# The 64 one-hot tiles of a block in three pieces of 16, 24 and 24 in place of four of 16, in a graph-network layer

## The chip, the core and the metric

One core of a Trainium2 chip runs the whole layer. The metric is device time in microseconds of one launch; the median of three runs is shown for the kernel before, and one further execution was profiled.

## What is computed

6250 nodes with 96 features, 206250 edges sorted by destination. Each node is normalised over its features and passed through a ReLU (h). Each edge sends h of its source plus its own 96 attributes to its destination, where the messages are summed. A two-layer network (96 to 192 to 96) follows, and is added to the node.

```python
h = jnp.maximum(_layernorm(x, axis=-1), 0.0)
m = h[src] + edge_attr
aggr = jax.ops.segment_sum(m, dst, num_segments=N_NODES)
hidden = jax.nn.relu(aggr @ W1 + b1)
mlp_out = hidden @ W2 + b2
out = x + (1.0 + eps[0]) * h + mlp_out
```

## The kernel before, in words

The nodes form 49 blocks of 128. Since the edges are sorted by destination, the edges of a block lie in one stretch. The sum over an edge's own attributes is a matmul of edge rows with one-hot rows of the destination (`sum_edges`, L1012). For h of the sources the kernel does not fetch rows in 45 of the blocks; it builds, for the 128 destinations of a block, a count matrix over all source nodes (`adj`), and multiplies it with h, which stays in SBUF (`sum_slots`, L1019). The last four blocks are "gathered" blocks: their edges' h rows are fetched from DRAM and added to the edge rows by indirect DMAs that GpSimd issues (L490), 40 for each gathered block, and their edge sums are attached to blocks 14, 24, 34 and 42 (`ATTACHED`, L36).

The count matrix of a block comes from 64 small matmuls of two one-hot tiles each, one tile pair for two destinations. VectorE makes the tiles with `one_hots` (L560): an `is_equal` of keys with a row of marks, `z` for the high part of the source number (98 columns for each tile) and `lo_hot` for the low part (128 columns). `chunk(b, c)` (L710) makes one piece: a `z` instruction and a `lo_hot` instruction of 16 tiles. TensorE uses them in eight octets of eight tiles (`octet`, L1006). ScalarE copies each octet's result from PSUM into `adj` (`read_octet`, L857).

Every engine has its own list of instructions, written out by hand in a loop over the 45 blocks, and semaphores between them:

- VectorE, block b (L747 to L780): piece 0; in even blocks `pick` (L637), which needs a window of keys that GpSimd has fetched (L461); piece 1; the edge one-hots of block b+1 (`edge_hots`, L699); in blocks 14, 24, 34, 42 the one-hots of the gathered edges (`gathered_hots`, L725); the last addition of block b-4 (`finish`); the join of the two halves of the sums of block b-2 (`next_join`, L735); pieces 2 and 3; in blocks 2 to 10 a part of the residual (L670). A piece waits until TensorE has used the same tiles of the block before (`oct_done`, L713). In blocks 0 and 1 the edge one-hots of the next block stand elsewhere: behind the piece c with b + c = 3 (L777).
- TensorE, block b (L1075 to L1132): octets 0 to 7, and behind each some of the 49 slot matmuls of block b-1. Behind octet 2 (octet 1 in block 0) come the turn of the joined sums of block b-2 (L1026), the edges of an attached gathered block, which wait for all 40 gathers, the edges of block b, and the network of earlier blocks. Octets 0, 2, 4 and 6 wait for a new piece.
- ScalarE, block b (L923 to L950): the eight copies, and behind that of octet 2 (octet 1 in block 0), among others, `next_hots` (L915), which widens the edge one-hots of block b+1 and waits for VectorE's.
- SyncE (L383 to L400): loads the edges of block b as soon as the edge sums of block b-3 are done, which frees the buffer; behind block 5's loads come those of the first gathered block. One queue, in order.
- GpSimd (L482 to L493): 40 gathers for each of the four gathered blocks, 160 in all, one after the other, and one fetch of a key window after every 25/3 gathers; it waits for a gathered block's loads, and the buffer of a gathered block is free for the one after next.

The tiles of `z` and `lo_hot` lie in one buffer for a whole block; a piece is a slice of it.

Of the kernel before, what the change touches and what calls it, by code (L numbers as in the profile page):

```python
# [16 lines left out]
CHUNK = 16  # L17
CHUNKS = TPB // CHUNK
OCT = 8
OCTS = TPB // OCT  # L20
GROUP = 32
# [25 lines left out]
def build(nc, x, src, dst, edge, w1, b1, w2, b2, eps, out):  # L47
# [31 lines left out]
    with ExitStack() as ctx:  # L79
# [23 lines left out]
        z_home = sb("z", [P, CHUNKS, CHUNK, ZW], F16)  # L103
        lo_home = sb("lo_hot", [P, CHUNKS, CHUNK, P], F16)
        z = [z_home[:, k, :, :] for k in range(CHUNKS)]
        lo_hot = [lo_home[:, k, :, :] for k in range(CHUNKS)]
# [16 lines left out]
        steps = lo_home[0:DP + 1, :, :, :].rearrange("p k t n -> p (k t n)").bitcast(I32)[:, 0:DW]  # L123
# [11 lines left out]
        slo = lo_home[0:DP + 1, :, :, :].rearrange("p k t n -> p (k t n)")[:, 0:DK * P].rearrange("p (k n) -> p k n", n=P)  # L135
        SH = PAIRS + 1
        shi = z_home[0:DP + 1, :, :, :].rearrange("p k t n -> p (k t n)")[:, 0:DK * SH].rearrange("p (k n) -> p k n", n=SH)
# [397 lines left out]
        def _(v):  # L535
# [174 lines left out]
            def chunk(b, c):  # L710
                at = TPB * (b % 2) + CHUNK * c
                if b >= 1:
                    v.wait_ge(oct_done, b * OCTS + (2 * c + 2 - OCTS))  # L713
                one_hots(z[c], key2[b // 2 % 2][:, 0, at:at + CHUNK, :], z_marks, CHUNK, ZW)
                one_hots(lo_hot[c], key2[b // 2 % 2][:, 1, at:at + CHUNK, :], iota_z, CHUNK, P).then_inc(z_ready, 1)

# [30 lines left out]
            for b in range(NM):  # L747
# [27 lines left out]
                for c in range(2, CHUNKS):  # L775
                    chunk(b, c)
                    if b + c == CHUNKS - 1:  # L777
                        edge_hots(b + 1)
# [26 lines left out]
            def general_block(b):  # L805
# [3 lines left out]
                with v.Fori(0, passes):  # L809
# [17 lines left out]
                    for c in range(CHUNKS):  # L827
                        one_hots(z[c], key2[0][:, 0, CHUNK * c:CHUNK * (c + 1), :], z_marks, CHUNK, ZW)
                        one_hots(lo_hot[c], key2[0][:, 1, CHUNK * c:CHUNK * (c + 1), :], iota_z, CHUNK, P).then_inc(g_z, 1)
# [154 lines left out]
        def _(pe):  # L984
# [21 lines left out]
            def octet(o):  # L1006
                for t in range(OCT):
                    at = OCT * (o % 2) + t
                    last = nc.tensor.matmul(oct_ps[:, o % 2, P * t:P * t + ZW], lo_hot[o // 2][:, at, :], z[o // 2][:, at, :], start=True, stop=True)  # L1009
# [65 lines left out]
            for b in range(NM):  # L1075
                here, behind = attached(b), attached(b - 1)
                for o in range(OCTS):
                    if o % 2 == 0:
                        pe.wait_ge(z_ready, b * CHUNKS + (o // 2 + 1))
# [76 lines left out]
            def general_block(b):  # L1156
                pe.wait_ge(g_sums, b)
                nc.tensor.matmul(agg_ps[0][:, 0:2 * C], zeros[:, :], hl[:, 0, :], start=True, stop=False, skip_group_check=True)
                with pe.Fori(0, passes):
# [7 lines left out]
                    for o in range(OCTS):  # L1167
                        if o % 2 == 0:
# [37 lines left out]
```

## Time and profile before

| what | value |
|---|---|
| median of the runs | 544.33 us (543.67 to 544.64, 3 runs) |
| profiled execution | 545.28 us |
| its span, first to last instruction | 543.4 us |
| granted TensorE clock, mean over the span | 0.988 |
| busy: TensorE / VectorE / ScalarE / GpSimd | 482.1 / 484.4 / 418.8 / 337.3 us |
| `z` pieces: number, mean | 180, 966 ns |
| `lo_hot` pieces: number, mean | 180, 1216 ns |
| gathers: number, mean | 160, 1866 ns |

The span is shorter than the execution by 1.9 us, what lies around the first and the last instruction. PE is TensorE, PEld its weight loads, DVE VectorE, ACT ScalarE, POOL GpSimd, SP SyncE. A line such as L561 is that of a helper, here of `one_hots`. A number in brackets behind a timeline row is the idle time of that engine just before, and what ended it.

### The profile page before, as it was taken

To read this page: it belongs to the slowest core of one execution; us is meant where nothing else is said; L and a number is where in the kernel's file an instruction comes from. 1 tells how busy PE (TensorE), PEld (TensorE's weight loads), DVE (VectorE), ACT (ScalarE), POOL (GpSimd) and SP (SyncE) were. 2 spreads that over 40 slices of the span, in tenths; PEclk is the share of its full clock that TensorE was granted. 3 is DMA by queue.
4 is the path that set the end of the run, shared out by engine and by line. 5 is a ranking of instruction groups with operands and counts; after the bars stand their busy time and mean duration, and the time that the engine had idled before them with its cause. 6 is when DMAs were issued, how large, how long until landed. Compare 5 with 4: busy or idle time off the path is not lost.

```text
span 543.4 us, 23317 instructions
## 1 busy us (share of the span) xinstructions
PE 482.1 (89%) x9560; PEld 459.4 (85%) x9560; DVE 484.4 (89%) x712; ACT 418.8 (77%) x637; POOL 337.3 (62%) x200
## 2 busy tenths in 40 slices
PE   0415899999999959999999899999998999999995
PEld 0315789999899949999999889999997999999994
DVE  6996999999999967979999888999997889999961
ACT  0798787888888836888888678888885888888771
POOL 1310002888888888888888888888888888700000
PEclk9999999999999979999999999999998999999999
DMA  7789988988888987999888789998986888876000
GB/s 199 243 266 270 265 289 264 270 236 212 242 235 234 251 239 180 275 256 309 222 236 236 181 227 276 291 262 236 241 219 162 205 229 241 210 228 204 7 10 19
DMA packets 99110, 120.56 MB, mean 222 GB/s; under 512 B 71161, under 2 KB 72793, under 8 KB 98871
## 3 DMA queue, kind: packets, MB, share of 16 engines
q1 hardware_dynamic: 74854, 108.13, 64.2%
q0 software_dynamic: 24144, 10.89, 15.9%
q8 instruction: 77, 1.26, 1.0%
q14 instruction: 35, 0.28, 0.2%
HBM read 112.50 MB, written 6.48 MB: 219 GB/s over the span
## 4 chain that ended last, share of the span: by engine, by line
PE 55%; POOL 16%; ACT 7%; issue 7%; SPq 6%; DVE 4%; DMA 4%; DVEq 0%; ACTq 0%; POOLq 0%
PE agg_ps L1021 21%; PE oct_ps L1009 15%; POOL gathered_edges L490 14%; PE agg_ps L1015 12%; PE key_ps L1033 4%; ACT gathered_edges L894 3%; PE mlp_ps L1038 3%; POOL win L461 2%; ACT adj L858 2%; DMA gathered_edges<-h_rows,gather_src 1%; DMA gathered_edges<-in_dst 1%; SPq L351 1%; DVE lo_hot L561 1%; DMA dst<-in_dst 1%; SPq L353 1%
## 5 line engine op out<-in xcount | busy, mean ns | idle before, releaser
L858 ACT ACTIVATE adj<-oct_ps 128x784 f16<-128x784 f32 x360 | 299.3, 865 | 84.9 <-PE oct_ps L1009 80.3
L490 POOL DMA_INDIRECT gathered_edges<-h_rows,gather_src x160 | 298.6, 1866 | 48.8 <-issue 48.8
L1021 PE MATMUL agg_ps<-hl,adj 128*128 128x192 f16 x2205 | 234.4, 247 | 0.9 <-issue 0.6
L561 DVE TENSOR_TENSOR lo_hot<-iota_z,key 128x2048 f16<-128x2048 f16 x180 | 218.9, 1216 | 0.0
L1009 PE MATMUL oct_ps<-z,lo_hot 128*128 128x98 f16 x2880 | 191.7, 209 | 15.4 <-DVE lo_hot L561 7.4
L561 DVE TENSOR_TENSOR z<-z_marks,key 128x1568 f16<-128x1568 f16 x180 | 173.9, 966 | 10.4 <-PE oct_ps L1009 10.4
L1009 PEld LDWEIGHTS oct_ps<-z,lo_hot 128*128 128x128 f16 x2880 | 165.4, 99 | 18.4 <-issue 7.6
L1021 PEld LDWEIGHTS agg_ps<-hl,adj 128*128 128x128 f16 x2205 | 174.4, 98 | 3.5 <-issue 0.9
L1015 PE MATMUL agg_ps<-edges,hot 128*32 128x96 f32 x3600 | 86.6, 251 | 7.8 <-issue 5.3
L1015 PEld LDWEIGHTS agg_ps<-edges,hot 128*32 128x32 f32 x3600 | 76.4, 112 | 14.0 <-issue 6.8
L461 POOL DMA_INDIRECT win<-packed_keys,row_i x23 | 33.1, 1439 | 71.8 <-DMA gathered_edges<-in_edge_attr 60.9
L921 ACT ACTIVATE hot<-hot 128x1280 f32<-128x1280 f16 x44 | 56.2, 1278 | 9.2 <-PE agg_ps L1015 5.8
L561 DVE TENSOR_TENSOR hot<-iota_z,rel 128x1280 f16<-128x1280 f16 x44 | 36.3, 825 | 1.5
L733 DVE TENSOR_REDUCE agg<-agg_ps 128x96 f32<-128x192 f32 x45 | 15.9, 354 | 19.4 <-PE agg_ps L1021 19.0
L1033 PE MATMUL key_ps<-aggT,w_sb 96*96 96x128 f32 x180 | 30.6, 293 | 1.6 <-issue 1.2
L871 ACT ACTIVATE hid<-key_ps,b_sb 96x128 f32<-96x128 f32 x90 | 27.2, 354 | 2.2 <-PE mlp_ps L1038 1.5
L1038 PE MATMUL mlp_ps<-w_sb,hid 97*128 97x96 f32 (+1 forms) x180 | 27.0, 273 | 1.2 <-ACT hid L871 0.7
L1033 PEld LDWEIGHTS key_ps<-aggT,w_sb 96*96 96x96 f32 x180 | 21.3, 165 | 7.5 <-issue 1.4
L1038 PEld LDWEIGHTS mlp_ps<-w_sb,hid 97*128 97x128 f32 (+1 forms) x180 | 24.2, 194 | 1.6 <-ACT hid L871 0.9
L894 ACT ACTIVATE gathered_edges<-x_sb,shift,rstd 128x96 f32<-128x96 f32 x49 | 17.9, 455 | 0.2 <-DVE shift L585 0.2
L1026 PE MATMUL key_ps<-ident,agg 128*96 128x128 f32 x45 | 12.6, 281 | 5.5 <-DVE agg L733 4.4
L723 DVE TENSOR_TENSOR ob<-x_sb,mlp_ps 128x96 f32<-128x96 f32 x45 | 11.1, 247 | 6.8 <-PE mlp_ps L1038 6.8
(126 smaller groups left out, 184.1 us busy)
## 6 DMA issues: line engine op xcount, KB each, us to landing
edges<-in_edge_attr SPq DMA_DIRECT2D x180, 480.0 KB
gathered_edges<-in_edge_attr SPq DMA_DIRECT2D x16, 480.0 KB
dst<-in_dst SPq DMA_DIRECT2D x180, 5.0 KB
gathered_edges<-h_rows,gather_src POOLq DMA_INDIRECT x160
out<-ob SPq DMA_DIRECT2D x45, 48.0 KB
packed_keys<-adj SPq DMA_DIRECT2D x1, 1632.0 KB, 5.9
h_rows<-gathered_edges SPq DMA_DIRECT2D x1, 1200.0 KB, 9.6
h_rows<-gathered_edges SPq DMA_DIRECT2D x1, 1152.0 KB, 8.8
```

Of the source, the lines that this page charges most:

```text
L461: nc.gpsimd.indirect_dma_start(out=to[:, :, :].rearrange("p e two -> p (e two)"), out_offset=None, in_=keys_dram, in_offset=bass.IndirectO ...
L490: nc.gpsimd.indirect_dma_start(out=gathered[k][:, g, t, :], out_offset=None, in_=h_dram, in_offset=bass.IndirectOffsetOnAxis(ap=gather_src ...
L561: return nc.vector.tensor_tensor(out.rearrange("p t (w two) -> p t w two", two=2), marks[0:out.shape[0], 0:width].rearrange("p (o w two) - ...
L858: return nc.scalar.activation(adj[k][:, :, 2 * OCT * o:2 * OCT * (o + 1)].rearrange("p h (t q) -> p t h q", q=2), oct_ps[:, o % 2, :].rear ...
L871: last = nc.scalar.activation(to[0:C, j, :], key_ps[0:C, at + P * j:at + P * (j + 1)], ACT.Relu, bias=b1_sb[:, j:j + 1])
L894: last = nc.scalar.activation(h_sb[:, t, :], x_sb[:, t, :], ACT.Relu, bias=shift[:, t:t + 1], scale=rstd[:, t:t + 1])
L921: nc.scalar.activation(hot[b % 2][:, :, :], hot16[:, :, :], ACT.Copy).then_inc(hot_ready, 1)
L1009: last = nc.tensor.matmul(oct_ps[:, o % 2, P * t:P * t + ZW], lo_hot[o // 2][:, at, :], z[o // 2][:, at, :], start=True, stop=True)
L1015: last = nc.tensor.matmul(sums[GROUP * g:GROUP * (g + 1), :], hots[:, g * GT + t, :], rows[:, g, t, :], start=fresh and t == 0, stop=False ...
L1021: last = nc.tensor.matmul(agg_ps[buf][:, 0:2 * C], adj[buf][:, h, :], hl[:, h, :], start=False, stop=(h == NT - 1), skip_group_check=True)
L1033: last = nc.tensor.matmul(key_ps[0:C, at + P * j:at + P * (j + 1)], w1_sb[:, j, :], turned_sums[:, :], start=True, stop=True)
L1038: last = nc.tensor.matmul(mlp_ps[:, at:at + C], hidden_values[0:C + 1 - j, j, :], w2_sb[0:C + 1 - j, j, :], start=(j == 0), stop=(j == H - 1))
```

## The change

The boundaries of the pieces, in octets, become a table, `CHUNK_OCTS = (0, 2, 5, 8)`: octets 0 and 1, 2 to 4, and 5 to 7, which are 16, 24 and 24 tiles. VectorE makes three pieces per block instead of four. A piece waits until the last of its own octets of the block before is done. TensorE waits for a new piece at octets 0, 2 and 5. The work between pieces keeps its place in the list by piece number: edge one-hots, `finish` and the join still follow piece 1, now 40 tiles into the block and not 32. In block 1 the edge one-hots of block 2 followed piece 2 of four; they now follow piece 2 of three, the last. The buffers stay the same size and are declared without the piece dimension. The general path for other inputs (`general_block`) gets the same pieces.

```diff
-CHUNK = 16
-CHUNKS = TPB // CHUNK
 OCT = 8
 OCTS = TPB // OCT
+CHUNK_OCTS = (0, 2, 5, 8)
+CHUNKS = len(CHUNK_OCTS) - 1
...
-        z_home = sb("z", [P, CHUNKS, CHUNK, ZW], F16)
-        lo_home = sb("lo_hot", [P, CHUNKS, CHUNK, P], F16)
-        z = [z_home[:, k, :, :] for k in range(CHUNKS)]
-        lo_hot = [lo_home[:, k, :, :] for k in range(CHUNKS)]
+        z = sb("z", [P, TPB, ZW], F16)
+        lo_hot = sb("lo_hot", [P, TPB, P], F16)
...
             def chunk(b, c):
-                at = TPB * (b % 2) + CHUNK * c
+                first, last = OCT * CHUNK_OCTS[c], OCT * CHUNK_OCTS[c + 1]
+                at = TPB * (b % 2)
                 if b >= 1:
-                    v.wait_ge(oct_done, b * OCTS + (2 * c + 2 - OCTS))
-                one_hots(z[c], key2[b // 2 % 2][:, 0, at:at + CHUNK, :], z_marks, CHUNK, ZW)
-                one_hots(lo_hot[c], key2[b // 2 % 2][:, 1, at:at + CHUNK, :], iota_z, CHUNK, P).then_inc(z_ready, 1)
+                    v.wait_ge(oct_done, (b - 1) * OCTS + CHUNK_OCTS[c + 1])
+                one_hots(z[:, first:last, :], key2[b // 2 % 2][:, 0, at + first:at + last, :], z_marks, last - first, ZW)
+                one_hots(lo_hot[:, first:last, :], key2[b // 2 % 2][:, 1, at + first:at + last, :], iota_z, last - first, P).then_inc(z_ready, 1)
...
                 for c in range(2, CHUNKS):
                     chunk(b, c)
-                    if b + c == CHUNKS - 1:
+                    if b < 2 and c == 2:
                         edge_hots(b + 1)
...
                 for t in range(OCT):
-                    at = OCT * (o % 2) + t
-                    last = nc.tensor.matmul(oct_ps[:, o % 2, P * t:P * t + ZW], lo_hot[o // 2][:, at, :], z[o // 2][:, at, :], start=True, stop=True)
+                    last = nc.tensor.matmul(oct_ps[:, o % 2, P * t:P * t + ZW], lo_hot[:, OCT * o + t, :], z[:, OCT * o + t, :], start=True, stop=True)
...
-                    if o % 2 == 0:
-                        pe.wait_ge(z_ready, b * CHUNKS + (o // 2 + 1))
+                    if o in CHUNK_OCTS:
+                        pe.wait_ge(z_ready, b * CHUNKS + (CHUNK_OCTS.index(o) + 1))
```

Where it moves work, first on VectorE in block 1 (from its `keep` up to the first piece of block 2; `hl` is a part of the feature split, `rel` and `hot` are the edge one-hots of block 2). Before:

```order
L680 TENSOR_SCALAR keep<-mlp_ps 128x1 [waits falls_done]
L561 TENSOR_TENSOR z<-z_marks,key 128x1568 [waits oct_done]
L561 TENSOR_TENSOR lo_hot<-iota_z,key 128x2048
L591 SCALAR_TENSOR_TENSOR hl<-gathered_edges,hl 128x25x96 [waits high_ready,h_ready]
L561 TENSOR_TENSOR z<-z_marks,key 128x1568 [waits oct_done]
L561 TENSOR_TENSOR lo_hot<-iota_z,key 128x2048
L703 TENSOR_TENSOR rel<-dst,gbase 128x80 [waits hot_ready,ids_in2]
L561 TENSOR_TENSOR hot<-iota_z,rel 128x1280 [waits rel_ready]
L561 TENSOR_TENSOR z<-z_marks,key 128x1568 [waits oct_done]
L561 TENSOR_TENSOR lo_hot<-iota_z,key 128x2048
```

The same stretch in the changed kernel:

```order
L678 TENSOR_SCALAR keep<-mlp_ps 128x1 [waits falls_done]
L559 TENSOR_TENSOR z<-z_marks,key 128x2352 [waits oct_done]
L559 TENSOR_TENSOR lo_hot<-iota_z,key 128x3072
L589 SCALAR_TENSOR_TENSOR hl<-gathered_edges,hl 128x25x96 [waits high_ready,h_ready]
L559 TENSOR_TENSOR z<-z_marks,key 128x2352 [waits oct_done]
L559 TENSOR_TENSOR lo_hot<-iota_z,key 128x3072
L701 TENSOR_TENSOR rel<-dst,gbase 128x80 [waits hot_ready,ids_in2]
L559 TENSOR_TENSOR hot<-iota_z,rel 128x1280 [waits rel_ready]
```

The edge one-hots of block 2 stood between the last two pieces; they now stand behind the last, and both pieces ahead of them are longer.

VectorE again, in a later odd block, from piece 0 on (`ob` is `finish`, `agg` the join, `x_sb` the residual). Before:

```order
L561 TENSOR_TENSOR z<-z_marks,key 128x1568 [waits oct_done,key_read]
L561 TENSOR_TENSOR lo_hot<-iota_z,key 128x2048
L561 TENSOR_TENSOR z<-z_marks,key 128x1568 [waits oct_done]
L561 TENSOR_TENSOR lo_hot<-iota_z,key 128x2048
L703 TENSOR_TENSOR rel<-dst,gbase 128x80 [waits hot_ready,ids_in0]
L561 TENSOR_TENSOR hot<-iota_z,rel 128x1280 [waits rel_ready]
L723 TENSOR_TENSOR ob<-x_sb,mlp_ps 128x96 [waits res_ready,out_done]
L733 TENSOR_REDUCE agg<-agg_ps 128x96 [waits aggT_done,agg_done]
L561 TENSOR_TENSOR z<-z_marks,key 128x1568 [waits oct_done]
L561 TENSOR_TENSOR lo_hot<-iota_z,key 128x2048
L561 TENSOR_TENSOR z<-z_marks,key 128x1568 [waits oct_done]
L561 TENSOR_TENSOR lo_hot<-iota_z,key 128x2048
```

The changed kernel:

```order
L559 TENSOR_TENSOR z<-z_marks,key 128x1568 [waits oct_done,key_read]
L559 TENSOR_TENSOR lo_hot<-iota_z,key 128x2048
L559 TENSOR_TENSOR z<-z_marks,key 128x2352 [waits oct_done]
L559 TENSOR_TENSOR lo_hot<-iota_z,key 128x3072
L701 TENSOR_TENSOR rel<-dst,gbase 128x80 [waits hot_ready,ids_in0]
L559 TENSOR_TENSOR hot<-iota_z,rel 128x1280 [waits rel_ready]
L722 TENSOR_TENSOR ob<-x_sb,mlp_ps 128x96 [waits res_ready,out_done]
L732 TENSOR_REDUCE agg<-agg_ps 128x96 [waits aggT_done,agg_done]
L559 TENSOR_TENSOR z<-z_marks,key 128x2352 [waits oct_done]
L559 TENSOR_TENSOR lo_hot<-iota_z,key 128x3072
```

The join stands behind 40 tiles and not 32, in front of 24 and not 32, and each of the long instructions is half as long again.

## Rows read from the trace of the kernel before

**Rows 1.** The chain that ended last, near block 14: start us, us, what
```profile
191.58 6.07 DMA gathered_edges<-h_rows,gather_src
```

**Rows 2.** Busy time by stretch: length, PE, PEld, DVE, ACT, POOL, clock, DMA
```profile
195.00:205.00 10.00, 6.05 (x161) 5.45 (x161) 6.68 (x9) 2.03 (x3) 8.44 (x5) 0.66 0.71 187
...
255.00:305.00 50.00, 50.00 (x1021) 48.42 (x1019) 49.51 (x66) 42.90 (x63) 42.99 (x24) 1.00 0.90 236
```

**Rows 3.** Groups by form, whole span: busy us, mean ns, idle before
```profile
L490 POOL DMA_INDIRECT gathered_edges<-h_rows,gather_src x160 | 298.6, 1866 | 48.8 <-issue 48.8
...
L561 DVE TENSOR_TENSOR lo_hot<-iota_z,key 128x2048 f16<-128x2048 f16 x180 | 218.9, 1216 | 0.0
...
L561 DVE TENSOR_TENSOR z<-z_marks,key 128x1568 f16<-128x1568 f16 x180 | 173.9, 966 | 10.4 <-PE oct_ps L1009 10.4
...
L561 DVE TENSOR_TENSOR hot<-iota_z,rel 128x1280 f16<-128x1280 f16 x44 | 36.3, 825 | 1.5
```

**Rows 4.** Timeline, GpSimd and VectorE, blocks 28 and 29: start us, us, instruction
```profile
350.63 1.22 DVE L561 TENSOR_TENSOR lo_hot<-iota_z,key 128x2048 f16<-128x2048 f16 x1
...
351.55 1.72 POOL L490 DMA_INDIRECT gathered_edges<-h_rows,gather_src  x1 [0.30 <-issue]
351.76 0.97 DVE L561 TENSOR_TENSOR z<-z_marks,key 128x1568 f16<-128x1568 f16 x1
...
352.65 1.22 DVE L561 TENSOR_TENSOR lo_hot<-iota_z,key 128x2048 f16<-128x2048 f16 x1
...
353.79 0.97 DVE L561 TENSOR_TENSOR z<-z_marks,key 128x1568 f16<-128x1568 f16 x1
...
354.67 1.22 DVE L561 TENSOR_TENSOR lo_hot<-iota_z,key 128x2048 f16<-128x2048 f16 x1
...
355.04 2.26 POOL L490 DMA_INDIRECT gathered_edges<-h_rows,gather_src  x1 [0.30 <-issue]
```

**Rows 5.** Timeline, GpSimd while VectorE stands still, block 14
```profile
203.40 1.54 POOL L490 DMA_INDIRECT gathered_edges<-h_rows,gather_src  x1 [0.30 <-issue]
...
206.56 0.98 DVE L561 TENSOR_TENSOR z<-z_marks,key 128x1568 f16<-128x1568 f16 x1 [4.88 <-PE oct_ps L1009]
```

**Rows 6.** The chain, first and last of three long GpSimd operations
```profile
95.73 4.49 POOL gathered_edges L490
...
157.20 3.97 POOL win L461
```

**Rows 7.** One line by stretch, L490: sets 0 and 3 of 40 gathers
```profile
L490 POOL DMA_INDIRECT gathered_edges<-h_rows,gather_src x40: 1531/1724/4487, 93.1 to 191.6; - x40
...
L490 POOL DMA_INDIRECT gathered_edges<-h_rows,gather_src x40: 1540/1722/2607, 381.2 to 471.8; - x40
```

**Rows 8.** Timeline, TensorE at the gathered edges of blocks 14 and 42
```profile
197.79 3.43 PE L1015 MATMUL agg_ps<-gathered_edges,hot 128*32 128x96 f32 x80 [1.80 <-DMA gathered_edges<-h_rows,gather_src]
...
499.10 1.86 PE L1015 MATMUL agg_ps<-gathered_edges,hot 128*32 128x96 f32 x80
```

**Rows 9.** Timeline, ScalarE and TensorE in blocks 1 and 2
```profile
61.67 1.27 ACT L921 ACTIVATE hot<-hot 128x1280 f32<-128x1280 f16 x1 [3.36 <-DVE hot L561]
...
63.72 0.54 PE L1009 MATMUL oct_ps<-z,lo_hot 128*128 128x98 f16 x8 [1.68 <-ACT adj L858]
...
69.23 0.32 PE L1026 MATMUL key_ps<-ident,agg 128*96 128x128 f32 x1 [0.25 <-DVE agg L733]
```

**Rows 10.** Timeline, joins (DVE) and turns (PE), blocks 24, 28 and 31
```profile
304.47 0.35 DVE L733 TENSOR_REDUCE agg<-agg_ps 128x96 f32<-128x192 f32 x1
...
305.09 0.27 PE L1026 MATMUL key_ps<-ident,agg 128*96 128x128 f32 x1
...
349.48 0.35 DVE L733 TENSOR_REDUCE agg<-agg_ps 128x96 f32<-128x192 f32 x1
...
351.30 0.27 PE L1026 MATMUL key_ps<-ident,agg 128*96 128x128 f32 x1
...
381.24 0.28 PE L1026 MATMUL key_ps<-ident,agg 128*96 128x128 f32 x1
```

More of the change, by code:

```diff
@@ L122, in build @@
         S = scratch[1][:, 0:DW]
-        steps = lo_home[0:DP + 1, :, :, :].rearrange("p k t n -> p (k t n)").bitcast(I32)[:, 0:DW]
+        steps = lo_hot[0:DP + 1, :, :].rearrange("p t n -> p (t n)").bitcast(I32)[:, 0:DW]
         S_lo = scratch[1][:, DW:2 * DW]
@@ L134, in build @@
         shift = sb("shift", [P, NT])
-        slo = lo_home[0:DP + 1, :, :, :].rearrange("p k t n -> p (k t n)")[:, 0:DK * P].rearrange("p (k n) -> p k n", n=P)
+        slo = lo_hot[0:DP + 1, :, :].rearrange("p t n -> p (t n)")[:, 0:DK * P].rearrange("p (k n) -> p k n", n=P)
         SH = PAIRS + 1
-        shi = z_home[0:DP + 1, :, :, :].rearrange("p k t n -> p (k t n)")[:, 0:DK * SH].rearrange("p (k n) -> p k n", n=SH)
+        shi = z[0:DP + 1, :, :].rearrange("p t n -> p (t n)")[:, 0:DK * SH].rearrange("p (k n) -> p k n", n=SH)
         s_v = sb("s_v", [DP + 1, 3, DK], I32)
@@ L827, in general_block @@
                     for c in range(CHUNKS):
-                        one_hots(z[c], key2[0][:, 0, CHUNK * c:CHUNK * (c + 1), :], z_marks, CHUNK, ZW)
-                        one_hots(lo_hot[c], key2[0][:, 1, CHUNK * c:CHUNK * (c + 1), :], iota_z, CHUNK, P).then_inc(g_z, 1)
+                        first, last = OCT * CHUNK_OCTS[c], OCT * CHUNK_OCTS[c + 1]
+                        one_hots(z[:, first:last, :], key2[0][:, 0, first:last, :], z_marks, last - first, ZW)
+                        one_hots(lo_hot[:, first:last, :], key2[0][:, 1, first:last, :], iota_z, last - first, P).then_inc(g_z, 1)
                     v.reg_add(total_passes, total_passes, 1)
@@ L1167, in general_block @@
                     for o in range(OCTS):
-                        if o % 2 == 0:
-                            pe.wait_ge(g_z, n * CHUNKS + (o // 2 + 1))
+                        if o in CHUNK_OCTS:
+                            pe.wait_ge(g_z, n * CHUNKS + (CHUNK_OCTS.index(o) + 1))
                         pe.wait_ge(g_oct_read, n * OCTS + o)
```

## The prediction

> **What bounds the kernel now.** I read the chain of waits first, then the busy times by stage, then the groups of instructions, then the timeline. The chain hands over once between engines that matter. Up to 191.58 us it is GpSimd's own queue, which issues the indirect gathers of the first of four blocks whose neighbours are fetched whole; the last of these lands 6.07 us after its issue at 191.58 [rows 1], and TensorE, in block 14, stands 1.80 us for it [rows 8]. From 197.8 us on the chain is TensorE. In 255 to 305 us it is busy for all of 50.00 us, VectorE for 49.51 [rows 2]. The reader should see that both look full and only one counts: VectorE's waits are small because its work is sized to TensorE's block of some 10 us, and a shorter VectorE block would only wait longer.
>
> The engine to watch is the third. GpSimd is busy for 42.99 of those 50 us [rows 2], and a gather lasts 1866 ns in the mean [rows 3], but 1.54 us where VectorE has been standing still for 4.88 us [rows 5]. The timeline shows why it varies: the gather issued at 351.55 begins inside a `lo_hot` that ends at 350.63 + 1.22 = 351.85 and itself ends 1.42 us after that; the one at 355.04 begins inside a `lo_hot` that ends at 355.89 and ends 1.41 us after that [rows 4]. So a gather that starts while a one-hot instruction runs is held to the end of that instruction, and needs 1.42 us more. The next one starts 0.30 us later. The mean hold is therefore 1.866 - 1.42 = 0.45 us.
>
> **The change, part by part.**
>
> *Fewer instructions.* By start-to-start times a `z` costs VectorE 0.89 us and a `lo_hot` 1.14 [rows 4]. The two shapes differ by 480 elements and 250 ns [rows 3], 0.521 ns per element, which leaves 0.073 us of fixed cost for each. Two instructions fewer per block give 0.146 us, 6.6 us over 45 blocks. I cost this at nothing: up to block 14 TensorE waits for the gathers anyway, after it TensorE has no idle time to give back [rows 2]. If that cover were gone it would be worth those 6.6 us.
>
> *The first two blocks.* In block 1 pieces 1 and 2 both stand ahead of the edge one-hots of block 2, and each has 8 tiles more: 8 x (98 + 128) x 0.521 ns = 0.94 us, so 1.9 us in all. ScalarE already waits 3.36 us for those one-hots, and TensorE's octet 5 then waits 1.68 us for ScalarE, which reads the octets in order behind it [rows 9]. Queued behind TensorE are the edge sums of block 2; SyncE waits for these, then issues block 5's loads and the loads of the first gathered block, which GpSimd waits for. TensorE's turn of block 0's sums stands 0.25 us for VectorE today [rows 9]; that wait is taken up by the delay, which leaves about 1.6 us of the 1.9. The first gather, now at 93.1 [rows 7], goes to 94.7. Bounds: 0 (the loads land no later) and 1.9.
>
> *Longer holds.* A 24-tile `z` lasts 966 + 784 x 0.521 = 1374 ns and its `lo_hot` 1749; start to start 1.30 and 1.67, a pair 2.97 us against 2.03. Now the 16-tile rhythm fits the gathers: an unheld gather needs 1.54 + 0.30 = 1.84 us, a pair lasts 2.03, so one gather per pair finds its gap after a short hold (0.30 at 351.55). With 2.97 nothing fits: 1.84 after a gap the next gap of a 24-tile pair is up to 1.13 us away. A gather that arrived at no particular moment would be held for the sum of d x d / 2 over the block's long instructions, divided by the block (TensorE's turns of blocks 26 and 29 start 351.30 and 381.24 [rows 10], three blocks apart: 9.98 us each). Before: four pairs of 0.966 and 1.216 and the edge one-hots of 0.825 [rows 3] give 5.16 / 9.98 = 0.52; measured 0.45, the rhythm is worth 0.07. After: one such pair, two of 1.374 and 1.749, and 0.825 give 6.49 / 9.98 = 0.65. A set of 40 gathers has 4.8 key windows among them, 44.8 operations on the same queue. If the rhythm is kept the hold grows by 0.13, 5.9 us per set; if it is lost, by 0.20, 9.0 us per set. If each operation took a whole pair, a block would hold three operations and, in its other 2.0 us, 1.1 more: 4.1, and a set would take 44.8 / 4.1 x 9.98 = 109 against 93.4 now (last starts 191.6 and, three sets on, 471.8 [rows 7]), 16 us more. Nothing gained is the other end. I take 9.0, since 2.97 and 1.84 have no rhythm.
>
> The Trainium skill has a rule that speaks against such a hold: SBUF — State Buffer, section "Who interferes with whom", says that a `tensor_tensor` meets GpSimd only where GpSimd reads SBUF, and that an earlier probe saw it stall no DMA. By that rule alone this term would be nothing. The trace differs here: 1.72 and 2.26 us with a running `tensor_tensor` against 1.54 without.
>
> *Where that comes out.* Set 0 takes 191.6 - 93.1 = 98.5 us now, 7.4 above a regular 39 gathers (93.4 less one gather, 2.3). Three of its operations missed their gap and lost 2.2 us each; the first and the last of the three are the rows of 4.49 and 3.97 us [rows 6]. After: 91.1 + 9.0 = 100.1 with no missed gap, plus the 1.6 of the start: 3.2 us later than now; with all three missed again 9.8. I take one, **5.4 us** later at block 14. Blocks 24 and 34 have room. For block 42 GpSimd's last gather starts at 471.8 and lands 6.1 later, 477.9; TensorE needs it at 499.10 [rows 8]: 21.2 us to spare. Three more sets at +9.0 are 27.0, so the gathers come **5.8 us** late. After such a stand TensorE's clock is down: 80 edge matmuls took 3.43 us at block 14, in a stretch with a granted clock of 0.66 [rows 2], between the levels of 1.2 and 2.4 GHz, and 1.86 us at block 42 [rows 8]. That adds **1.6 us**. The key windows ride the same queue: 102.4 / 4.8 = 21.3 us for each window against 20.0 for its two blocks, so they lose their lead at the gathers' pace, and I put them into the same wait.
>
> *The join.* Piece 1 stands ahead of the join of two blocks back, which so comes 0.95 us later. In a plain block it ends at 349.83 and TensorE turns it at 351.30 [rows 10]: hidden, 0.5 left, of which the longer wait for octet 4 in place of 3 may take some. In block 24 it ends at 304.82 and is turned at 305.09: TensorE would wait 0.7 there, and at most as much in block 34. These 1.4 us shift TensorE, not GpSimd, and so come out of the wait at block 42. Nothing added. The pieces themselves are covered by the same slack: piece 1 is finished over a microsecond of VectorE work (0.825 and 0.35 [rows 3, 10]) ahead of the join, and octet 2, which needs it, runs just ahead of the turn.
>
> **Sum:** 5.4 + 5.8 + 1.6 = 12.8 on the profiled execution's 545.28 us: 558.1. The runs' median of 544.33 lies 0.95 below that execution, so 557. Own range: with 5.9 per set and no missed gap set 0 is level (+0.1), nothing is late at block 42 and the joins cost 1.4: 546 in the runs. With 12 per set and one missed gap, 8.4 + 14.8 + 1.6 = 24.8: 569.
>
> **The rivals.**
>
> *No longer hold.* What delays a gather is then not the vector instruction's length. Sets keep their 93.4, the start costs 1.6 and the joins 1.4: 547. Against it stands that both gathers of [rows 4] end 1.41 to 1.42 us after the end of a `lo_hot`. The rule of the Trainium skill's SBUF — State Buffer, section "Who interferes with whom", would give this time.
>
> *Faster: the missed gaps go.* All three fell in the first stage, in a 16-tile `lo_hot` followed at once by the next `z`, an order that now stands only at piece 0. If the holds grow by little and these three do not come again, set 0 is 6.6 - 1.6 = 5.0 us early, the 1.80 us wait and its 1.6 of slow clock go, and the joins take 1.4 back: -2.0, 542. It decides as soon as set 0 takes less than some 95 us from first to last start. For it: no missed gap in the other three sets. Against it: it needs the hold to stay.
>
> *Much slower: a whole pair each.* With 16 us per set block 14 comes 91.1 + 16 - 98.5 + 1.6 = 10.2 late, block 42 another 48 - 21.2 = 26.8, and 1.6: 583. It decides where gathers in the 24-tile stretches start 2.97 us apart. Against it: pick, edge one-hots, join and VectorE's own waits give every block short instructions to slip in at.
>
> **How the numbers follow.** Forecast, between 550 and 569: 0.62. Kept rhythm, 546 to 550: 0.13. No longer hold: 0.09. Missed gaps gone: 0.07. Whole pair: 0.09. The range of 546 to 570 takes in the first two and half of the third. About 0.2%, 1.1 us, is what a measurement of this kernel can tell from no change. Faster 0.08 (the missed gaps and a sliver of the third), same 0.06, slower 0.86.
>
> **What would show it.** `z` of 2352 elements near 1.37 us and `lo_hot` of 3072 near 1.75; gathers' mean above 2.0 us, ending 1.42 us after the end of a vector instruction; last starts of the four sets near 197, 299, 402 and 504; TensorE idle for GpSimd's gathers at block 14 for some 7 us and at block 42 for some 5. The prediction is wrong if the mean gather stays at 1.87, if block 42 does not wait, or if TensorE waits for VectorE's pieces in the plain blocks.

## The result and the profile after

| | before | after |
|---|---|---|
| median of the runs, us | 544.49 (539.3 to 547.7, 10 runs) | 555.43 (552.1 to 563.4, 10 runs) |
| ratio, 95% interval | | 1.022 (1.017 to 1.027) |
| profiled execution, us | 545.28 | 562.36 |

Slower by 10.9 us, where 12.7 was forecast. Ratios and intervals here and below leave out executions more than 1.5% above the fastest of their kernel, and the changed kernel's profiled execution is such a one, 6.9 us above its median: read its trace for mechanisms, and the medians and ratios for sizes. The lines of the changed kernel are numbered a little lower (gathers L488, windows L459, one-hots L559, edges L1014).

Groups by form, the answer to [rows 3] (busy us, mean ns, idle before):

```profile
L488 POOL DMA_INDIRECT gathered_edges<-h_rows,gather_src x160 | 329.5, 2060 | 48.8 <-issue 48.8
...
L559 DVE TENSOR_TENSOR lo_hot<-iota_z,key 128x3072 f16<-128x3072 f16 x90 | 157.6, 1751 | 0.0
L559 DVE TENSOR_TENSOR z<-z_marks,key 128x2352 f16<-128x2352 f16 x90 | 123.9, 1377 | 40.2 <-PE oct_ps L1008 39.9
```

The mean gather grew by 194 ns (forecast 200). VectorE's wait for TensorE ahead of a `z` grew from 10.4 to 40.2 us: it stands because TensorE is late. Part of that only changed place, as its wait ahead of the join fell from 19.0 to 6.0 us.

The four sets, one line by stretch (min/median/max ns, first and last start), the answer to [rows 7]:

```profile
L488 POOL DMA_INDIRECT gathered_edges<-h_rows,gather_src x40: 1538/2245/3117, 100.8 to 204.6; - x40
L488 POOL DMA_INDIRECT gathered_edges<-h_rows,gather_src x40: 1538/1718/2795, 208.0 to 304.7; - x40
L488 POOL DMA_INDIRECT gathered_edges<-h_rows,gather_src x40: 1538/2130/3092, 306.6 to 409.3; - x40
L488 POOL DMA_INDIRECT gathered_edges<-h_rows,gather_src x40: 1540/2058/3087, 411.2 to 510.9; - x40
```

From the last start of set 0 to that of set 3 it is 306.3 us, 102.1 a set (93.4 before, 102.4 forecast). TensorE at the gathered edges of blocks 14 and 42, timeline, the answer to [rows 8]:

```profile
209.41 3.35 PE L1014 MATMUL agg_ps<-gathered_edges,hot 128*32 128x96 f32 x80 [5.62 <-DMA gathered_edges<-h_rows,gather_src]
...
515.65 3.43 PE L1014 MATMUL agg_ps<-gathered_edges,hot 128*32 128x96 f32 x80 [5.66 <-issue]
```

Block 42 now stands 5.66 us and then runs its 80 matmuls in 3.43 in place of 1.86. The view names no releaser ("issue"); the start 4.7 us after the last gather's, as 209.41 is 4.8 after 204.6, does.

A plain stretch of GpSimd and VectorE, timeline, the answer to [rows 4]:

```profile
284.89 1.38 DVE L559 TENSOR_TENSOR z<-z_marks,key 128x2352 f16<-128x2352 f16 x1
285.44 2.25 POOL L488 DMA_INDIRECT gathered_edges<-h_rows,gather_src  x1 [0.30 <-issue]
286.19 1.75 DVE L559 TENSOR_TENSOR lo_hot<-iota_z,key 128x3072 f16<-128x3072 f16 x1
287.85 0.97 DVE L559 TENSOR_TENSOR z<-z_marks,key 128x1568 f16<-128x1568 f16 x1
287.99 2.25 POOL L488 DMA_INDIRECT gathered_edges<-h_rows,gather_src  x1 [0.30 <-issue]
...
290.55 1.54 POOL L488 DMA_INDIRECT gathered_edges<-h_rows,gather_src  x1 [0.30 <-issue]
```

The gather at 285.44 starts inside a `z` that ends at 284.89 + 1.38 = 286.27, and ends at 287.69, 1.42 later; the one at 287.99 starts inside a `z` that ends at 288.82, and ends 1.42 later.

The start, timeline of ScalarE, TensorE and GpSimd, the answer to [rows 9] and [rows 6]:

```profile
63.49 1.27 ACT L921 ACTIVATE hot<-hot 128x1280 f32<-128x1280 f16 x1 [5.05 <-DVE hot L559]
...
65.64 0.73 PE L1008 MATMUL oct_ps<-z,lo_hot 128*128 128x98 f16 x8 [4.19 <-ACT adj L858]
...
67.44 0.86 PE L1008 MATMUL oct_ps<-z,lo_hot 128*128 128x98 f16 x8
...
72.45 1.86 PE L1014 MATMUL agg_ps<-edges,hot 128*32 128x96 f32 x80
...
95.69 4.78 POOL L459 DMA_INDIRECT win<-packed_keys,row_i  x1 [65.10 <-DMA gathered_edges<-in_edge_attr]
100.77 1.60 POOL L488 DMA_INDIRECT gathered_edges<-h_rows,gather_src  x1 [0.30 <-issue]
```

ScalarE waits 5.05 us for the edge one-hots (3.36 before), TensorE's octet 5 stands 4.19 (1.68), and the two octets that follow take 0.73 and 0.86 us in place of 0.54 and 0.52. The window ahead of the first gather is itself held for 4.78 us.

Waits of VectorE, grouped (line, releaser: us in total, times, longest):

```profile
DVE z L559 <- PE oct_ps L1008: 39.9, 25, 8.8
DVE keyT L639 <- DMA win<-packed_keys,row_i: 7.4, 3, 3.8
```

The second row is new: the key windows, which ride GpSimd's queue, come late for `pick` in blocks 12 and 14, timeline of VectorE:

```profile
172.90 0.29 DVE L639 TENSOR_SCALAR keyT<-win,base 128x128 f16<-128x128 int32 x1 [3.37 <-DMA win<-packed_keys,row_i]
...
196.96 0.29 DVE L639 TENSOR_SCALAR keyT<-win,base 128x128 f16<-128x128 int32 x1 [3.84 <-DMA win<-packed_keys,row_i]
```

TensorE, whose octet 2 and join of block 12 stand behind the first, begins block 12 3.2 us later than in the kernel before, and block 13 6.8.

### The profile page after: what moved, and what is told of

Its sections match the earlier page's. It is cut to its first block, busy times and chain, and to the rows that moved or that the text cites. A ratio compares the mean times of both kernels' runs of the same rounds, so it can differ in the third digit from the quotient of the medians.

```text
span 560.3 us, 23182 instructions
## 1 busy us (share of the span) xinstructions
PE 485.8 (87%) x9560; PEld 462.2 (82%) x9560; DVE 480.6 (86%) x622; ACT 419.5 (75%) x637; POOL 373.7 (67%) x200
## 3 DMA queue, kind: packets, MB, share of 16 engines
HBM read 112.50 MB, written 6.48 MB: 212 GB/s over the span
## 4 chain that ended last, share of the span: by engine, by line
PE 59%; POOL 17%; issue 7%; ACT 6%; DVE 6%; DMA 2%; SPq 2%; DVEq 0%; ACTq 0%; POOLq 0%
PE agg_ps L1020 22%; PE oct_ps L1008 16%; POOL gathered_edges L488 15%; PE agg_ps L1014 12%; PE key_ps L1032 4%; PE mlp_ps L1037 3%; ACT adj L858 2%; ACT gathered_edges L894 2%; POOL win L459 2%; DVE lo_hot L559 1%; DMA gathered_edges<-in_dst 1%; DMA gathered_edges<-h_rows,gather_src 1%; PE key_ps L1025 1%; DMA gathered_edges<-in_edge_attr 1%; DVE hot L566 1%
## 5 line engine op out<-in xcount | busy, mean ns | idle before, releaser
L488 POOL DMA_INDIRECT gathered_edges<-h_rows,gather_src x160 | 329.5, 2060 | 48.8 <-issue 48.8
L559 DVE TENSOR_TENSOR lo_hot<-iota_z,key 128x2048 f16<-128x2048 f16 x135 | 212.3, 1573 | 0.0
L559 DVE TENSOR_TENSOR z<-z_marks,key 128x1568 f16<-128x1568 f16 x135 | 167.4, 1240 | 40.2 <-PE oct_ps L1008 39.9
L1014 PE MATMUL agg_ps<-edges,hot 128*32 128x96 f32 x3600 | 87.9, 252 | 7.5 <-issue 4.1
L459 POOL DMA_INDIRECT win<-packed_keys,row_i x23 | 38.6, 1677 | 76.3 <-DMA gathered_edges<-in_edge_attr 65.1
L1014 PEld LDWEIGHTS agg_ps<-edges,hot 128*32 128x32 f32 x3600 | 77.6, 113 | 13.8 <-issue 5.7
L921 ACT ACTIVATE hot<-hot 128x1280 f32<-128x1280 f16 x44 | 56.1, 1275 | 23.5 <-PE agg_ps L1014 18.4
L559 DVE TENSOR_TENSOR hot<-iota_z,rel 128x1280 f16<-128x1280 f16 x44 | 36.3, 826 | 1.5
L1014 PE MATMUL agg_ps<-gathered_edges,hot 128*32 128x96 f32 x320 | 10.5, 306 | 11.3 <-issue 5.7
L1014 PEld LDWEIGHTS agg_ps<-gathered_edges,hot 128*32 128x32 f32 x320 | 9.5, 141 | 11.9 <-issue 11.7
L1025 PE MATMUL key_ps<-ident,agg 128*96 128x128 f32 x45 | 12.8, 285 | 7.2 <-DVE agg L732 5.4
```

The costliest lines, as they stand in the source:

```text
L459: nc.gpsimd.indirect_dma_start(out=to[:, :, :].rearrange("p e two -> p (e two)"), out_offset=None, in_=keys_dram, in_offset=bass.IndirectO ...
L488: nc.gpsimd.indirect_dma_start(out=gathered[k][:, g, t, :], out_offset=None, in_=h_dram, in_offset=bass.IndirectOffsetOnAxis(ap=gather_src ...
L559: return nc.vector.tensor_tensor(out.rearrange("p t (w two) -> p t w two", two=2), marks[0:out.shape[0], 0:width].rearrange("p (o w two) - ...
L921: nc.scalar.activation(hot[b % 2][:, :, :], hot16[:, :, :], ACT.Copy).then_inc(hot_ready, 1)
L1014: last = nc.tensor.matmul(sums[GROUP * g:GROUP * (g + 1), :], hots[:, g * GT + t, :], rows[:, g, t, :], start=fresh and t == 0, stop=False ...
L1025: return nc.tensor.transpose(key_ps[0:C, TURN_AT:TURN_AT + P], agg[:, :], ident[:, :])
```

## Experiments

The theory on record: longer one-hot instructions hold the gathers longer, so the gathered edges come late at blocks 14 and 42, and a late start adds to it. The rivals: the larger pieces cost TensorE time by their order, or the start is all. Medians are set against runs of the kernel before on the same chip.

**Fewer gathers (e5, e6).** In both kernels, in the gather loop:

```diff
+                        if t % 5 == 4:
+                            continue
```

and the wait for 32 of 40 gathers. Expected of four and of three pieces:

> Four pieces of 16 as before, with 32 of the 40 gathers of each gathered block left in (every fifth is left out, its slot keeps what lay there, so the gathered edges are not the reference's; all matmuls and one-hot work stay). A set of gathers then takes some 75 us in place of 93.4, and TensorE never waits for one: the theory of held gathers takes off the 1.8 us that it waits at block 14 and expects 541 to 544. The rival, that the pieces themselves cost TensorE time through later one-hots and joins, expects the same here; the pair with the next kernel decides.

> Three pieces of 16, 24 and 24, with the same 32 of 40 gathers left in. If the loss comes through late gathered edges at blocks 14 and 42, it goes but for the start of block 2 (2 to 3.5 us) and what key windows still make VectorE wait: 543 to 548, at most 4 over the kernel with four pieces and 32 gathers. If the larger pieces cost TensorE time by their order (one-hots and joins that come later in every block), 10 or more over it stay: 552 to 556.

Measured: 539.83 us with four pieces (ratio 0.992, 0.986 to 0.997), **539.02** with three (0.987, 0.981 to 0.993). Both lie below what was expected (541 to 544, 543 to 548), and all of the loss is gone. The trace of three pieces, groups and timeline:

```profile
L490 POOL DMA_INDIRECT gathered_edges<-h_rows,gather_src x128 | 268.7, 2099 | 39.0 <-issue 39.0
...
196.39 3.43 PE L1016 MATMUL agg_ps<-gathered_edges,hot 128*32 128x96 f32 x80
...
496.39 1.86 PE L1016 MATMUL agg_ps<-gathered_edges,hot 128*32 128x96 f32 x80
```

The single gather is as slow as ever (2099 ns), but TensorE does not stand for it (no bracket behind either row). The 3.43 us at block 14 is the lower clock (0.50 granted) all the same: TensorE has just stood 2.97 us for VectorE's join there. So within what the intervals tell, some 3 us either way, the order of the pieces is free in itself, and the 10.9 go through GpSimd's queue. Whether as gathered edges or as key windows the pair does not tell, as no `pick` waits for a window in either trace. The kernel before pays some 5 us for that queue as well.

**The start alone (e2).** The kernel before with the edge one-hots of block 2 behind the last piece of block 1:

```diff
-                    if b + c == CHUNKS - 1:
+                    if b < 2 and c == CHUNKS - 1:
```

> The kernel before, four pieces of 16, with one move: the edge one-hots of block 2 stand behind the last piece of block 1, not ahead of it. This is the start's part of the change alone. Hold theory: ScalarE waits near 5.4 us for these one-hots, the edge sums of block 2 end some 3 us later, the first gather starts 3 to 5 us later, mean gather stays at 1.87, block 42 does not wait: 546 to 549 us. If the start is the whole cause: 553 or more.

Measured 549.42 against 545.42, ratio 1.012 (1.006 to 1.019): 4.0 us, just above the 546 to 549 expected. Its timeline on GpSimd and TensorE:

```profile
95.66 5.24 POOL L461 DMA_INDIRECT win<-packed_keys,row_i  x1 [64.27 <-DMA gathered_edges<-in_edge_attr]
101.21 1.60 POOL L490 DMA_INDIRECT gathered_edges<-h_rows,gather_src  x1 [0.30 <-issue]
...
204.40 3.43 PE L1015 MATMUL agg_ps<-gathered_edges,hot 128*32 128x96 f32 x80 [5.56 <-DMA gathered_edges<-h_rows,gather_src]
```

With nothing but 16-tile instructions the first gather starts at 101.2, as late as in the changed kernel and 8.1 us later than before (3 to 5 were expected), and block 14 stands 5.56 us; block 42 does not wait.

**The start taken back (e3).** The changed kernel with these one-hots ahead of the last piece of block 1:

```diff
+                if b == 1:
+                    edge_hots(2)
                 for c in range(2, CHUNKS):
                     chunk(b, c)
-                    if b < 2 and c == 2:
+                    if b < 1 and c == 2:
```

> The changed kernel, with the edge one-hots of block 2 put ahead of piece 2 of block 1. Hold theory: ScalarE's wait in block 1 falls to some 2 us, the first gather starts within 1 to 2 us of the kernel before (93.1), the mean gather stays at 2.0 to 2.1 and block 42 still waits some 5 us: 549 to 554 us. If the start is the whole cause: 543 to 546.

Measured 552.85 us, ratio 1.013 (1.007 to 1.020), as expected: 7.4 us above the kernel before on its chip, where the changed kernel is 10.9 above. With e2 that splits the loss, roughly: some 4 us for the start, some 7 for the rate. Both rest on few executions, and the intervals allow 3 to 10 us for the start and 4 to 11 for the rate. In e3's trace, its longest execution (564.33 us), the first gather starts at 95.3, the mean gather is 2119 ns and block 42 still stands, for 9.59 us.

**24-tile instructions split (e1).** The changed kernel, each 24-tile instruction as two of 12, in the same order:

```diff
+                cuts = (first, last) if last - first == 16 else (first, first + 12, last)
+                for s, e in zip(cuts, cuts[1:]):
+                    one_hots(z[:, s:e, :], ..., e - s, ZW)
```

> The changed kernel, its pieces, waits and order kept, but each 24-tile instruction issued as two of 12 tiles (z 12, z 12, lo_hot 12, lo_hot 12, one signal at the end). If the hold of the gathers by long vector instructions is the cause: durations near 0.76 and 0.95 us, mean gather back to 1.85 to 1.95 us (2.06 in the changed kernel), a set of 40 gathers near 93 to 96 us, no wait for gathers at block 42, and 547 to 551 us, since the later start of the first gather stays. If the later join and edge one-hots cost TensorE the time: mean gather may fall, but the time stays at 553 to 558. If the start alone is the cause: also 553 to 558.

Measured **554.85**: a miss for the theory as it stood. The trace, sets 0, 2 and 3:

```profile
L488 POOL DMA_INDIRECT gathered_edges<-h_rows,gather_src x40: 1539/2084/5600, 101.3 to 205.1; - x40
...
L488 POOL DMA_INDIRECT gathered_edges<-h_rows,gather_src x40: 1538/1721/2589, 300.7 to 391.9; - x40
...
L488 POOL DMA_INDIRECT gathered_edges<-h_rows,gather_src x40: 1538/1763/3151, 393.9 to 487.4; - x40
```

Sets 2 and 3 are back at about the old pace (91.2 and 93.5 us from first to last start; set 3 took 90.6 before), and block 42 does not wait. But set 0 takes 103.8 us from first to last start, with a gather of 5.60 us in it: something beyond the length of an instruction holds gathers there. The time itself is that of the rivals (553 to 558): that the start is all is spoken against by e2's 4.0 us, that the order costs TensorE by e6.

**Other pieces (e4).** 16, 16 and 32 tiles:

```diff
-CHUNK_OCTS = (0, 2, 5, 8)
+CHUNK_OCTS = (0, 2, 4, 8)
```

> The changed kernel with pieces of 16, 16 and 32 tiles: the join and the edge one-hots of a block stand behind 32 tiles as in the kernel before, the last two pieces are one. By the sum of d x d / 2 the mean hold is (2 x 1.206 + (1.78 x 1.78 + 2.28 x 2.28) / 2 + 0.34) / 9.98 = 0.70 us, a little more than with 16, 24, 24. Hold theory: mean gather 2.05 to 2.15 us, sets of 102 to 106 us, a wait at block 42, 555 to 563 us. If the place of the join and the longer middle piece were the cause: 545 to 549, as both are back.

Measured 547.9 us, ratio 1.001 (0.997 to 1.005), a second miss (one of its ten executions took 1660 us, unexplained). Its longest instructions are the longest of all, yet the mean gather is 1962 ns. The timeline shows why:

```profile
274.48 1.78 DVE L559 TENSOR_TENSOR z<-z_marks,key 128x3136 f16<-128x3136 f16 x1
274.70 2.98 POOL L488 DMA_INDIRECT gathered_edges<-h_rows,gather_src  x1 [0.30 <-issue]
276.18 2.29 DVE L559 TENSOR_TENSOR lo_hot<-iota_z,key 128x4096 f16<-128x4096 f16 x1
277.98 1.90 POOL L488 DMA_INDIRECT gathered_edges<-h_rows,gather_src  x1 [0.30 <-issue]
278.38 0.97 DVE L559 TENSOR_TENSOR z<-z_marks,key 128x1568 f16<-128x1568 f16 x1
```

A pair of 32 tiles lasts 278.38 - 274.48 = 3.90 us, and two gathers fit into it. The sum of d x d / 2 takes the gathers to arrive at random; they arrive in step with the instruction ends that let them go. The time is also what the rival expected, that the place of the join and the longer middle piece cost TensorE (545 to 549); against that stands e6, where both are late and cost nothing that can be told.

**All instructions of 8 tiles (e9, e10, e11).** Four pieces, four pieces with early edge one-hots, and three pieces, with every piece cut into instructions of 8 tiles:

```diff
+                for s in (0, 8):
+                    one_hots(z[c][:, s:s + 8, :], ..., z_marks, 8, ZW)
```

> The kernel before with each instruction of 16 tiles split in two of 8 (0.48 and 0.61 us by 0.521 ns per element and 0.073 fixed). The sum of d x d / 2 falls from 5.16 to 2.7 us per block, so a gather is held 0.27 us at random in place of 0.45: mean gather 1.65 to 1.75 us, a set some 86 to 89 us, no wait of TensorE at block 14. Eight more instructions of 0.073 us are 0.58 us of VectorE per block. Hold theory with VectorE's slack enough: 538 to 543. If the fixed cost makes VectorE the bound: 545 to 555.

> As the kernel before it in this list, with the edge one-hots of block 2 ahead of piece 2 in block 1 besides. By the theory the two add: the first gather starts some 1 to 2 us sooner and the time is 0 to 2 us below the other's: 537 to 542. If VectorE is the bound, 545 to 555.

> The changed order of three pieces (16, 24, 24 tiles, edge one-hots of block 2 behind the last), every instruction split to 8 tiles. The holds are then those of the four pieces split to 8, and only the late start of block 2 (2 to 3.5 us) and the later join set the two apart. Hold theory: a mean gather of 1.65 to 1.75 us, no wait at block 42, 541 to 546. If three pieces cost time in themselves, by where the work between them stands, 550 to 556 stays whatever the gathers take.

Measured 550.11 (ratio 1.013, 1.006 to 1.019), 550.81 (1.011, 1.006 to 1.015) and **558.01** (1.026, 1.020 to 1.032): all slower, with mean gathers of 1948, 2000 and 2000 ns where 1650 to 1750 was expected. Timeline of the first:

```profile
287.51 1.85 POOL L490 DMA_INDIRECT gathered_edges<-h_rows,gather_src  x1 [0.30 <-issue]
287.87 1.03 DVE L561 TENSOR_TENSOR z<-z_marks,key 128x784 f16<-128x784 f16 x2
288.82 1.28 DVE L561 TENSOR_TENSOR lo_hot<-iota_z,key 128x1024 f16<-128x1024 f16 x2
289.67 1.86 POOL L490 DMA_INDIRECT gathered_edges<-h_rows,gather_src  x1 [0.30 <-issue]
```

Gathers start 2.16 us apart, one for each pair of 16 tiles, now four instructions of 2.16 us together (2.03 before). Here shorter instructions do not speed the gathers up; they make the pair longer, and the gathers keep its step. VectorE's own time grows too: its wait ahead of `z` falls to 0.2 us in all. From 70 to 190 us it is busy for 119.62 of 120 us and TensorE for 113.03 (117.90 before), which is the rival that e9 named, VectorE as the bound; TensorE goes from 0.4 us ahead of the kernel before at block 2 to 5.8 behind at block 14. It wins that back, as it does not stand there for gathers and runs the 80 matmuls in 1.86 us, and the profiled execution, the shortest of the six, takes 545.34 us: where the others lose their time no trace shows. The third kernel holds one gather for 6.40 us (the second one for 6.48):

```profile
118.38 6.40 POOL L488 DMA_INDIRECT gathered_edges<-h_rows,gather_src  x1 [0.30 <-issue]
```

**Both causes removed (e7), and the kernel before with early one-hots (e8).** The edits of e1 and e3 together, and that of e3 in the kernel before:

> The changed order with each instruction of 24 tiles split in two of 12, and the edge one-hots of block 2 ahead of the last piece of block 1: both causes that the theory names are taken away together. If the hold (rate of a set) and the late start are the whole loss, 544 to 549. If each alone was worth what it showed alone (0.6 and 2.6 us), 551 to 553: then something else in the first set, such as key windows that come late at the pick, carries the rest.

> Four pieces of 16 as before, with the edge one-hots of block 2 put ahead of piece 2 in block 1 in place of between pieces 2 and 3. If the time hangs on when the first gather can start, its start moves up by at most one piece (1.9 us) and the 1.8 us that TensorE waits at block 14 go: 542 to 545. If the last octets of block 1 then wait as long as block 2 gains, no change: 544 to 546.

e7: 550.67 us, ratio 1.006 (1.002 to 1.010): most of the loss is gone, not all. e8: 543.98, ratio 0.997 (0.992 to 1.001): no gain that the measurement can tell, and the nearest to a better version that was found. In e7's first set stands a gather of 6.12 us, timeline:

```profile
115.66 6.12 POOL L488 DMA_INDIRECT gathered_edges<-h_rows,gather_src  x1 [0.30 <-issue]
115.90 1.22 DVE L559 TENSOR_TENSOR lo_hot<-iota_z,key 128x2048 f16<-128x2048 f16 x1
117.03 1.45 DVE L559 TENSOR_TENSOR z<-z_marks,key 128x1176 f16<-128x1176 f16 x2
118.40 1.83 DVE L559 TENSOR_TENSOR lo_hot<-iota_z,key 128x1536 f16<-128x1536 f16 x2
120.13 0.24 DVE L701 TENSOR_TENSOR rel<-dst,gbase 128x80 f16<-128x80 int32 x1
120.41 0.83 DVE L559 TENSOR_TENSOR hot<-iota_z,rel 128x1280 f16<-128x1280 f16 x1
```

It ends at 121.78, 1.41 us after `rel` ends at 120.37. Six earlier ends passed it by. Between successive one-hots there is no gap (each begins before the one ahead has ended); between `rel` and `hot`, where VectorE waits for its own result, there is one of 0.04 us.

**Idle moments put in (e12).** e7 with two such waits per block:

```diff
+                if c == 1:
+                    v.wait_ge(z_ready, b * CHUNKS + 1)
...
+                if c == 1:
+                    made.then_inc(z_made, 1)
+                    v.wait_ge(z_made, b + 1)
```

> The kernel with three pieces, 24-tile instructions split in two of 12 and early edge one-hots of block 2 (550.67 us, 1.0061 of the kernel before), with two waits of VectorE for itself added in each block: ahead of piece 1, and between the z and the lo_hot instructions of piece 1. Such a wait leaves VectorE idle for 34 ns where successive instructions otherwise overlap by 80 to 95, about 0.115 us each, 0.23 per block. In the trace without them five gathers of the first set are held past several instruction ends, up to 6.1 us, for 12.9 us together, and those that run longest are let go at the 34 ns between rel and hot. If an idle moment of VectorE is what lets them go, the longest gather of the first set falls to some 3 us, the set from 106.6 to 96 to 100 us, and the time to 545 to 548. If the missed ends have another cause, the set stays at 104 or more and the time at 550 to 554.

Measured 546.23 us against 544.91; the interval of the ratio is the one that e7 had (1.002 to 1.010), so the gain in time is not shown. The trace is plain, set 0 and block 14:

```profile
L489 POOL DMA_INDIRECT gathered_edges<-h_rows,gather_src x40: 1541/1996/2870, 94.7 to 189.1; - x40
...
199.93 3.07 PE L1026 MATMUL agg_ps<-gathered_edges,hot 128*32 128x96 f32 x80
```

The longest gather is 2.87 us, the set takes 94.4 us from first to last start (105.1 in e7), and block 14 does not wait for gathers (TensorE stands 3.31 us for VectorE's join just ahead of them). But TensorE's block starts, against the kernel before, go from 0.5 us ahead at block 2 to 3.6 behind at block 14: the idle moments cost VectorE time in every block, which eats the gain.

**What the traces add up to.** For each gather, time above the unheld 1.54 us was split into the part up to 1.42 us past the end of the instruction that ran 0.12 us after its start, and the part past later ends; both are summed over all gathers of one trace (that of e3 is left out). Ratios stand for the times, as the runs come from several chips.

| kernel | ratio to before | mean gather ns | held to first end, us | past later ends, us | set 0, us | block 14 / 42 stand, us |
|---|---|---|---|---|---|---|
| before | 1 | 1866 | 48.5 | 3.1 | 98.5 | 1.8 / 0 |
| after | 1.022 | 2060 | 82.3 | 0.4 | 103.8 | 5.6 / 5.7 |
| e1, split to 12 | 1.021 | 1931 | 52.4 | 9.8 | 103.8 | 4.1 / 0 |
| e2, late start | 1.012 | 1884 | 49.6 | 5.0 | 98.6 | 5.6 / 0 |
| e4, 16-16-32 | 1.001 | 1962 | 64.9 | 2.1 | 96.5 | 3.4 / 0 |
| e7, e1 and e3 | 1.006 | 1987 | 57.2 | 13.8 | 105.1 | 2.6 / 0 |
| e9, four pieces of 8s | 1.013 | 1948 | 44.5 | 20.4 | 95.3 | 0 / 0 |
| e10, e9 with early one-hots | 1.011 | 2000 | 40.4 | 32.9 | 103.8 | 2.4 / 0 |
| e11, three pieces of 8s | 1.026 | 2000 | 37.6 | 35.5 | 109.3 | 3.2 / 0 |
| e12, e7 with idle moments | 1.006 | 1902 | 56.1 | 1.1 | 94.4 | 0 / 0 |

The change adds 34 us in the first column of holds. Splitting takes that back and pays in the second, in e1, e7, e10 and e11 above all in set 0. The ratios do not follow the holds alone: e1 has 20 us less of them than the changed kernel and the same time, e7 and e12 the same ratio with 71.0 and 57.2 us.

## Why the prediction was right, and which of its terms was mis-sized

*The hold* was right in its rule, and in size for this change. Gathers end 1.42 us after the end of the running instruction, their mean grew by 0.194 us (0.20 forecast for a lost rhythm), and three sets took 26.1 us more (27.0). The row of `z` shows 1.377 us (1.374), that of `lo_hot` 1.751 (1.749). The rival "no longer hold" falls with it. The Trainium skill, SBUF — State Buffer, section "Who interferes with whom", tells of an earlier probe in which `tensor_tensor` stalled no DMA. By that rule the time would have been the rival's 547 us, and 555.43 was measured. The same section of the Trainium skill says that a DMA which a VectorE instruction seems to stall is one whose descriptors GpSimd was kept from making. The trace agrees in so far as it is GpSimd's instruction that lengthens, 2.25 us against 1.54; what GpSimd waits for within it no run shows.

*Block 42* was right in the trace: stand 5.66 us (5.8), 80 matmuls 1.57 us slower at the lower clock (1.6), 0.50 granted from 515.6 to 519.2 us. That the stand agrees to 0.1 us is luck: up to block 42 the gathers were 2.1 us later against TensorE than forecast, the three sets 0.9 shorter, and TensorE went on 4.7 us after the last gather's start and not the 6.1 assumed. e1, e4 and e6 keep the change's order or its few pieces without the slow sets, and block 42 does not wait in any of them.

*The start* is the term that was mis-sized. Forecast: first gather 1.6 us later. Measured: 7.7 (100.77 against 93.1). The delay of the one-hots was as forecast (octet 5 at 65.64 against 63.72, 1.9 us). Not forecast was that TensorE's clock would be down after the longer stand. Busy time by stretch, the granted clock behind the busy times:

```profile
65.60:70.00 4.40, 4.36 (x45) 4.29 (x46) 4.02 (x5) 2.84 (x4) 0.00 (x0) 0.61 0.91 311
```

It is 0.61, between the levels of 1.2 and 2.4 GHz; the same work ran at 1.00 before (63.7 to 66.5 us). So block 2 begins 3.5 us late (70.05 against 66.55) and its edges 3.0 (72.45 against 69.47). Another 1.1 comes between these edges and the landing of the first gathered block's loads, so the window ahead of the first gather starts 4.1 us late (95.69 against 91.61), and it was then held for 4.78 us in place of 1.15: 3.6 more. e2 repeats all of it with the old pieces, for 4.0 us of the median.

*Block 14*, which rests on the start, came 11.6 us late in the profiled execution (209.41 against 197.79) and not 5.4. GpSimd's account: 7.7 from the start, 5.3 in the set (103.8 against 98.5), 13.0 at the last start, less 1.4, as TensorE went on 4.8 us after the last gather's start and not 6.2. The set came near the 102.3 forecast, but by another way: that held one missed gap, and here past-end holds come to 0.4 us in all 160 gathers, so the holds to the first end were longer than forecast for it. TensorE was 7.8 us late before it stood: 3.5 from block 2, and 3.6 more in block 12, whose piece 1 and join stand behind the late window (granted clock 0.88 from 172 to 186 us). The prediction had put the windows "into the same wait"; they have one of their own, but as the gathers still came last at block 14, it cost nothing further there. The whole profiled execution is 17.1 us longer than the one before, where the sum was 12.8; the medians are 10.9 apart. So the sum came close to the medians with its block 14 term at half of what the trace shows, and that is in part luck. The only trace of the changed kernel is of one of its longest executions, so how the 10.9 us of the medians split between block 14, the windows and block 42 stays open. e1's median, as long as the changed kernel's with no stand at block 42 in its trace, is a sign that block 42 does not carry its full 7.2 us in each.

*The instructions saved and the joins* were costed at nothing. e6 bears that out only as a sum with the late start of block 2, which it has too (3.3 us against e5): without late gathers three pieces stand at 539.02 and four at 539.83. What the saved instructions gave back, and what the start took, no run splits.

*The mean hold as a sum of d x d / 2* served for this change and failed as a rule, so that it gave the right size here was in part luck. It put e4 above the changed kernel and e9 below the kernel before; both came out the other way. The timelines read better by how many gathers go into one pair of instructions: one for 16 tiles (2.03 us), two for 32 (3.90), and for 24 (2.97) short holds and long ones in turn (gathers of 1.87, 3.06, 2.35 and 3.00 us from 102.68 on). By that reading "2.97 and 1.84 have no rhythm" was right, and 3.90 has one. It was made after the runs, and none was built to test it.

The rival of missed gaps that vanish had its condition half met: past-end holds fell from 3.1 to 0.4 us in the trace, but the first-end holds, 34 us more, outweighed them tenfold.

## What to carry to other kernels

Where GpSimd's indirect gathers run beside back-to-back VectorE work, cost a change of instruction length by the step in which gathers fit between instruction ends (a reading that no run here was built to test), not by the mean length, and look for the place where the slack of the gathers runs out: in the trace 26 us of slower gathers made TensorE stand 5.7 at block 42, because 21 were spare. Before the rate, check the start: in the trace a delay of 1.9 us at the head of a chain of waits became 7.7 at the first gather. And a cause that is confirmed by its trace rows may still not give its time back when removed, as splitting here traded one hold for another.

## What the runs showed of the hardware that was not expected

A gather can miss several instruction ends in a row and take up to 6.48 us (e10), when VectorE runs without a pause. Successive instructions overlap by 0.07 to 0.1 us. Over the traces of before, after and e1 to e11, of the ends at which a held gather could have gone (gone meaning that it ends within 25 ns of that end + 1.42 us), it was passed by at 102 of 1213 where the overlap was 72 to 86 ns, at 65 of 290 for 87 to 89 ns, at 63 of 106 for 90 to 92, and at 71 of 85 from 93 ns up; where VectorE paused for 31 to 36 ns between two instructions, at 4 of 97. In e12, with two pauses a block, no overlap over 86 ns was left among them, and past-end holds came to 1.1 us in all. What sets the overlap, and why a longer one shuts the gather out, stays open: no run here varied it directly.
